# Key 0's far queries by a contraction of one row, in banded attention

**Trace summary.** One profiled execution on the slowest core, in us unless ns is written; L12 is line 12 of the kernel. 1 busy time (PEld: TensorE's weight loads), 2 busy tenths in 40 slices (PEclk: granted clock), 3 DMA queues, 4 the chain that ended last, 5 costly groups with the idle time before them and its releaser, 6 DMA issues. The chain is left out here.

```text
span 2525.2 us, 38276 instructions
## 1 busy us (share of the span) xinstructions
PE 2265.8 (90%) x12822; PEld 1053.2 (42%) x12822; DVE 1549.1 (61%) x3524; ACT 1181.6 (47%) x1893; POOL 365.4 (14%) x457
## 2 busy tenths in 40 slices
PE   5899999957999999953799999999999967999998
PEld 3233333335777777732322222222222214666665
DVE  5877777536333333268888888888888505555555
ACT  3355655613344334310247777777777732222221
POOL 4134334331000000033300000000000011000000
PEclk8799999978999999976679999999999987999999
DMA  5322222120000000000501211211111010000000
GB/s 133 97 46 53 59 48 51 24 72 1 1 0 0 0 0 0 1 0 0 157 2 23 42 23 26 42 23 26 38 26 26 6 59 0 5 4 4 8 4 9
DMA packets 52726, 71.96 MB, mean 28 GB/s; under 512 B 20912, under 2 KB 39296, under 8 KB 48000
## 3 DMA queue, kind: packets, MB, share of 16 engines
q1 hardware_dynamic: 52608, 70.36, 11.6%
HBM read 52.97 MB, written 15.25 MB: 27 GB/s over the span
## 5 line engine op out<-in xcount | busy, mean ns | idle before, releaser
L671 DVE TENSOR_REDUCE att_negmax<-att_one 128x1 f32<-128x1024 f32 x512 | 603.3, 1220 | 126.8 <-PE att_one L498 126.6
L498 PE MATMUL att_st<-in_q,in_k 96*128 96x512 bf16 x1024 | 393.4, 387 | 12.8 <-ACT att_prob L626 4.9
L1478 PEld LDWEIGHTS moe_py<-moe_down,moe_hidden 128*128 128x128 f32 x3200 | 377.7, 192 | 62.6 <-issue 62.6
L498 PE MATMUL att_one<-in_k,in_q 96*128 96x512 bf16 x1024 | 361.9, 399 | 22.6 <-DVE att_negmax L671 14.1
L1478 PE MATMUL moe_py<-moe_down,moe_hidden 128*128 128x128 f32 x3200 | 378.9, 275 | 0.0
L626 ACT ACTIVATE HT<-att_st 128x512 f32<-128x512 f32 x512 | 279.8, 597 | 151.9 <-PE att_st L498 151.9
L626 ACT ACTIVATE att_prob<-att_st 128x512 f32<-128x512 f32 x512 | 278.0, 597 | 93.1 <-PE att_st L498 93.1
L1540 ACT ACTIVATE moe_hidden<-moe_pa,cols 128x512 f32<-128x512 f32 x256 | 176.2, 688 | 251.6 <-PE moe_pa L1468 250.8
L1583 DVE SCALAR_TENSOR_TENSOR moe_acc<-moe_py,moe_gch,moe_acc 128x128 f32<-128x128 f32 x480 | 135.2, 345 | 248.8 <-PE moe_py L1478 247.8
L498 PEld LDWEIGHTS att_st<-in_q,in_k 96*128 96x128 bf16 x1024 | 97.6, 97 | 430.4 <-ACT att_prob L626 191.0
L1468 PE MATMUL moe_pa<-HT,moe_up 128*128 (+1 forms) x576 | 261.7, 597 | 5.6 <-ACTq L1521 4.6
(11 more groups left out here) (243 smaller groups left out, 2243.8 us busy)
## 6 DMA issues: line engine op xcount, KB each, us to landing
in_q<-parts SPq DMA_DIRECT2D x48, 193.5 KB
in_k<-parts SPq DMA_DIRECT2D x48, 193.5 KB
in_q<-parts SPq DMA_DIRECT2D x48, 192.0 KB
in_k<-parts SPq DMA_DIRECT2D x48, 192.0 KB
parts<-OT SPq DMA_DIRECT2D x24, 258.0 KB, 6.6
parts<-OT SPq DMA_DIRECT2D x24, 256.0 KB, 4.5
att_recip<-rsum SPq DMA_DIRECT2D x128, 32.0 KB
X<-in_L_attn_x SPq DMA_DIRECT2D x4, 512.0 KB, 6.1
```

Source lines behind the costliest of these rows:

```text
L498: last = pe.matmul(dst[:, c:c + n], left[:, j, r * P:(r + 1) * P], right[:, j, t0:t0 + n], start=True, stop=not masks, skip_group_check=True)
L671: dve.tensor_reduce(negmax[buf][:, k:k + 1], one[k % 2][:, 0:width(r)], AX.X, ALU.max, negate=True).then_inc(one_free, 1)
L1478: last = pe.matmul(py[e % NB][:, t, :], hidden[:, e % NB, f, t * P:(t + 1) * P], down[:, e, f, :], start=f == 0, stop=f == FB - 1)
```

**Old kernel.**

| what | value |
| --- | --- |
| median of 3 runs | 2527.27 us (2514.5 to 2528.46) |
| the profiled execution | 2526.93 us |
| its span | 2525.2 us, granted TensorE clock 0.939 |
| PE busy | 2265.8 us, 90% |
| DVE busy | 1549.1 us, 61% |
| ACT busy | 1181.6 us, 47% |
| POOL busy | 365.4 us, 14% |
| banded attention, first to last score product | from 56.9 us to about 509 us |

**Computes.**

```python
def _attend_mask(T):
    idx = jnp.arange(T)
    dist = jnp.abs(idx[:, None] - idx[None, :])
    attend = dist <= WINDOW          # WINDOW = 128
    glb = idx < N_GLOBAL             # N_GLOBAL = 1
    return attend | glb[:, None] | glb[None, :]

logits = jnp.einsum('bhqd,bhkd->bhqk', q, k) * SCALE
logits = jnp.where(attend[None, None, :, :], logits, -jnp.inf)
weights = jax.nn.softmax(logits, axis=-1)
out = jnp.einsum('bhqk,bhkd->bhqd', weights, v)
```

**Change tried.** Queries from 256 on (from 512 on in the second run of columns) take only row 0 of the value tile and of the exponentials: a contraction over one partition. The mask product over key tile 0 stays for queries 128 to 255 alone. The columns below `near` keep the contraction over 128 rows. The scratch tensor `parts` has another order of dimensions (for both layers), its rows in SBUF come in another order, and the keys' three loads of 24 rows are one load of 72.

```diff
--- before.py
+++ after.py
@@ -292,7 +292,7 @@
 
 
     NBUF = 3
-    QK_LOADS = 16 * (2 * PARTS + 1)
+    QK_LOADS = 16 * (PARTS + 2)
     STORES = 16 * 2 * PARTS
 
     def __init__(self, nc, M, ctx, name, layer):
@@ -311,8 +311,8 @@
         self.qk_in = [sem(f"qk_in{i}") for i in range(n)]
         self.parts_out = [sem(f"parts_out{b}") for b in range(B)]
         self.cleaned = sem("cleaned")
-        self.qparts = self.parts[0].rearrange("b g d i h t -> (b g) i d (h t)")
-        self.kparts = self.parts[1].rearrange("b g d i h t -> (b g) (d i) (h t)")
+        self.qparts = self.parts[0].rearrange("b g i (d h) t -> (b g) i d (h t)", d=HD)
+        self.kparts = self.parts[1].rearrange("b g i (d h) t -> (b g) (i d) (h t)", d=HD)
 
     def staged(self, b, n):
 
@@ -337,7 +337,7 @@
 
         for n in ns:
             for i in range(PARTS):
-                sp.dma_start(self.parts[n, b].rearrange("g d i h t -> i (g d) h t")[i],
+                sp.dma_start(self.parts.rearrange("n b g i r t -> n b i g r t")[n, b, i],
                              self.staged(b, n)[:, i].rearrange("p t c -> p (t c)")).then_inc(self.parts_out[b], 16)
 
     def load(self, sp, v, s):
@@ -349,10 +349,10 @@
         def flat(t, a, b):
             return t[a:b].rearrange("r h t c -> r (h t c)" if self.banded else "r h t -> r (h t)")
         for i in range(PARTS):
-            rows = slice(PARTS * HD * i, PARTS * HD * (i + 1))
-            sp.dma_start(flat(self.Q[s], rows.start, rows.stop),
-                         self.qparts[v, i].unsqueeze(1).broadcast_to([HD, PARTS, columns])).then_inc(self.qk_in[s], 16)
-            sp.dma_start(flat(self.K[s], rows.start, rows.stop), self.kparts[v]).then_inc(self.qk_in[s], 16)
+            sp.dma_start(flat(self.Q[s], PARTS * i * HD, PARTS * (i + 1) * HD),
+                         self.qparts[v, i].unsqueeze(0).broadcast_to([PARTS, HD, columns])).then_inc(self.qk_in[s], 16)
+        sp.dma_start(flat(self.K[s], 0, KROWS),
+                     self.kparts[v].unsqueeze(0).broadcast_to([PARTS, PARTS * HD, columns])).then_inc(self.qk_in[s], 16)
         maxima = flat(self.Q[s], KROWS, KROWS + PARTS).rearrange("r (h c) -> r h c", c=2 * self.block)
         zeros = self.zero3[:].unsqueeze(1).broadcast_to([PARTS, G * NT // 2, 2 * self.block])
         sp.dma_start(maxima, zeros).then_inc(self.qk_in[s], 16)
@@ -848,11 +848,11 @@
                     dst = st[w % 2][:, n, :]
                     keys = K[buf][:, j, r, 0:P]
                     if r == 0:
-                        pe.matmul(dst, keys, Q[buf][:, j, 4 * half:4 * half + 4, 0:P],
-                                  start=True, stop=False, skip_group_check=True)
-                        c = P if half == 0 else 0
-                        last = pe.matmul(dst[:, c:], M["identB"][:], M["row0"][:, half * HALF + c:(half + 1) * HALF],
-                                         start=False, stop=True, skip_group_check=True)
+                        last = pe.matmul(dst, keys, Q[buf][:, j, 4 * half:4 * half + 4, 0:P],
+                                         start=True, stop=half == 1, skip_group_check=True)
+                        if half == 0:
+                            last = pe.matmul(dst[:, P:2 * P], M["identB"][:], M["row0"][:, P:2 * P],
+                                             start=False, stop=True, skip_group_check=True)
                     else:
                         a, b = window(r)
                         queries = Q[buf][:, j, a:b, :].rearrange("p t c -> p (t c)")
@@ -872,14 +872,20 @@
                     pe.wait_ge(prob_ready, NW * u + last_wave(0) + 3)
                 elif lo == window(r)[0]:
                     pe.wait_ge(masked, SELECTS * u + min(2 * r, SELECTS))
+                near = max(lo, min(hi, window(r)[1]))
                 for j in range(G):
-                    if r == 0:
-                        weights = wide[:, j, lo * P:hi * P]
-                    else:
+                    rows = o[32 * j:32 * j + HD + 1]
+                    if r == 0 and near > lo:
+                        last = pe.matmul(rows[:, lo * P:near * P], value(u, r, j), wide[:, j, lo * P:near * P],
+                                         start=True, stop=False, skip_group_check=True)
+                    elif r:
                         a = lo - window(r)[0]
-                        weights = prob[:, slot(r), j, a:a + hi - lo, 0:P]
-                    last = pe.matmul(o[32 * j:32 * j + HD + 1, lo * P:hi * P], value(u, r, j), weights,
-                                     start=r == 0, stop=False, skip_group_check=True)
+                        last = pe.matmul(rows[:, lo * P:hi * P], value(u, r, j), prob[:, slot(r), j, a:a + hi - lo, 0:P],
+                                         start=False, stop=False, skip_group_check=True)
+                for j in range(G if r == 0 else 0):
+                    last = pe.matmul(o[32 * j:32 * j + HD + 1, near * P:hi * P], value(u, r, j)[0:1],
+                                     wide[0:1, j, near * P:hi * P], start=near == lo, stop=False,
+                                     skip_group_check=True)
                 if r < 2 and (lo, hi) == runs(r)[-1]:
                     last.then_inc(prob_free, 1)
 
@@ -1807,7 +1813,7 @@
 
         M["XT"] = M["OT"][:, 0:B, :]
         for layer, block in ((0, BLOCK), (1, P)):
-            M[f"parts{layer}"] = nc.dram_tensor(f"parts{layer}", [2, B, UPB, HD, PARTS, G, NT * block], BF16,
+            M[f"parts{layer}"] = nc.dram_tensor(f"parts{layer}", [2, B, UPB, PARTS, 32, NT * block], BF16,
                                                 kind="Internal").ap()
         M["rsum"] = nc.dram_tensor("rsum", [NU, G, T], F32, kind="Internal").ap()
         M["passed"] = nc.alloc_semaphore("passed")
```

**Estimate beforehand.** The prediction took TensorE to set the banded attention's pace, busy 46.3 of 50 us. Per unit, 1.3 us less 0.20 left 1.1, cut by a fifth to 0.9; 16 units save 14 us, giving 2513 us, range 2500 to 2526.

**After the run.** New time over old: 1.0635, so slower.

| | before | after |
| --- | --- | --- |
| median | 2528.04 us | 2686.79 us (2674.3 to 2694.14, 5 runs) |
| ratio, 95% interval | | 1.0635 [1.0597, 1.0672] |
| span of the profiled run | 2525.2 us | 2685.1 us |
| granted TensorE clock, mean | 0.939 | 0.902 |
| PE busy | 2265.8 us | 2290.8 us |

The profile's page of the changed kernel begins with the busy times; its DMA lines give packets, megabytes and the share of 16 engines' time.

What follows compares the result with a forecast made beforehand.

Steps and rivals of the forecast that it cites:

- two DMA issues fewer per load: Merged key load saves two DMA issues per load; only loads ahead of each attention stage are exposed, under 1 us each way.
- Layer 1's attention was to stay as it is: Layer 1's attention, like the experts, was forecast to stay as it is.
- inside the band's units loads weren't to be exposed: Banded attention: only loads ahead of each attention stage were taken as exposed, under 1 us each way.
- one-row products that don't overlap: Banded attention: four heads' one-row value products run one after another, about 3 us more a unit, 45 in all, giving 2560 us.
- 1.3 us of mask products per unit: Each banded attention unit: mask products fall from 1.56 us to 0.24, so 1.3 us of TensorE time leave.
- 0.2 for the split group: Each banded attention unit: splitting one 512-column group of eight value instructions into two of 256 adds at most 0.20 us.
- a fifth for VectorE: Mask-product waves: VectorE needs 1.24 us for two score tiles, so a fifth comes off 1.1 us, leaving 0.9 a unit.

**Why the prediction was wrong.**

**The main cause.** The time rose by 6.35% because the rewritten stores and loads of the attention inputs ran on 3 or 4 DMA engines instead of 8 to 16. The change reordered the dimensions of the DRAM tensor between them and put a broadcast in front; that left the bytes as they were and made the outermost sizes 3 and 4. With the transfers and the scratch tensor put back and the rest of the change kept, the kernel took 2510.65 us, 0.9947 of before; with the new transfers alone, and all products as before, it took 2651.88 us, 1.0501 of before.

**How the engines show.** From 60 to 80 us of the changed kernel nothing but transfers ran, and the DMA share was 0.23 of 16 engines, 3.7 of them, at 88 GB/s; before, the same 20 us showed 0.79, 12.6 engines, at 222 GB/s. The packet count says it again. Of the 4-byte packets there were 9136 before and 7024 after, and of every other size as many as before. Take one extra packet per transfer and engine, and 16, 8 and 12 engines for the 48 stores, 96 query loads and 96 key loads of before: 768 + 768 + 1152 = 2688. After, with 4, 3 and 3 engines for 48, 96 and 32: 192 + 288 + 96 = 576. The difference is 2112, exactly that of the queue's 52608 and 50496 packets. Three more mixtures of narrow and wide transfers had counts of 51648, 51264 and 52224, each the one that this reckoning gave beforehand. The Trainium skill, "DMA: Bandwidth & Descriptors", section "Why a DMA increments its semaphore by 16 and not by 1", states that a DMA is split over the largest number of engines up to 16 that divides the slowest size above 1 of both access patterns. The counts agree with that rule: 128 rows against 32 give 16, 24 against 8 give 8, 24 against 24 give 12, 128 against 4 give 4, and 24 or 72 against 3 give 3.

**The step that failed.** The prediction priced the rewritten transfers as two DMA issues fewer per load, of which only those ahead of each attention stage are exposed, "under 1 us each way". It counted the issues alone, gave the reordered stores no term at all, and didn't look at the outermost sizes of the access patterns. That term measured 120.7 us at the two stage starts: 69.8 in layer 0 and 50.9 in layer 1. Two more steps fell with it. Layer 1's attention was to stay as it is, but both layers share the scratch tensor's code. And inside the band's units loads weren't to be exposed, but TensorE waited for one 13 times, 17.9 us in all, and these units took 59.8 us more than with the TensorE part of the change alone (463.9 against 404.1). The strongest case that was named for a slower kernel, one-row products that don't overlap, didn't happen: eight of them took 1.04 us, as eight full ones did. Its price of 3 us a unit was therefore never tested.

**How the stage starts grew.** All these transfers are issued by one queue in program order. In layer 0 the last six stores took 25.0 us to issue instead of 3.8, and the small transfers of the row maxima, for which the first scores of the band wait, are behind them in the queue: they were issued at 146.2 us instead of 81.8.

**What the stores and the loads did, each.** With stores of outer size 4 and loads of 8 the kernel took 2578.29 us in a single execution, 68 more than with the TensorE part alone; by the traces 69 of 71 us were at the stage starts, where four batches of stores stand between the projection and the first waves. With loads of outer size 3 and the stores of before it took 2581.74 us, 71 more, of which 49 were in the band's units and 20 at the stage starts. The two starts lose 120 us when stores and loads are both narrow, which is 31 more than 69 and 20; what makes these 31 us was not isolated. With stores of outer size 128 and loads of 8, by another order of the scratch tensor that keeps 32 rows together, it was back at 2510.6 us, so the place of the rows in DRAM isn't the cause of the stores' part. The loads were late with the scratch tensor of before too, so it isn't the cause of theirs. For the loads, the order in which rows are read changed with the outer size in every run.

**Late loads and the clock.** In the units a load has about twelve of a unit's 18 waves (a wave is the scores of one key tile for two heads) to arrive in. On 3 engines that was not enough, by 1.23 us in one typical unit. The load waits come to 17.9 us, but the narrow transfers cost 59.8 us in the units. The rest goes with the clock. With 11 of the 13 load waits TensorE fell to 1.2 GHz for some 7 to 10 us: a score tile of 387 columns took 0.53 instead of 0.34 us, and a part of a unit that takes 5.04 us at 2.4 GHz took 7.94. Over the units the mean granted clock was 0.88, against 0.99 with the TensorE part alone. The split of the 59.8 us between waits and clock is a reading of the trace and wasn't isolated. With the old products the same transfers cost only 10.6 us in the units, with load waits of 2.0 us and a mean clock of 0.97; TensorE then had 1.2 us more work per unit to cover the load. So the part that made TensorE faster made the narrow loads dearer, by 49 us.

**The TensorE part.** Its mechanism was right: fewer mask columns, and one-row products at the price of full ones. The prediction counted 1.3 us of mask products per unit less 0.2 for the split group, took off a fifth for VectorE, and came to 14 us. The stretch of a unit that holds the mask products, from the score tile ahead of them to the values of key tile 0, took 8.59 instead of 9.90 us; the values of key tile 0 with their neighbours took 2.78 instead of 2.66. That is 1.19 us a unit, 19.0 in all. In the profiled runs the 16 units took 20.3 us less, which includes a stretch at the lower clock at 376 us of the kernel before, with none there in the other; by the medians the whole kernel took 15.6 us less. The fifth for VectorE wasn't needed, as TensorE's waits for the reducer were 18.0 us instead of 18.3, so it is partly luck that 14 lies so near to 15.6.

**What to carry to other kernels.**

A reordered DRAM tensor or a broadcast in front can change how many DMA engines a transfer runs on, with the same bytes and fewer instructions; so compare the outermost sizes of both sides of every touched transfer before and after. Here stores on 16 engines with loads on 8 lost nothing (2510.6 us), and 3 or 4 engines lost the 159 us. Where a change rewrites transfers beside arithmetic, price each part by itself, and ask what a faster engine leaves of the time that hides its loads. A stage start shows it at once: a DMA share of 0.23 with nothing else running is four engines, not a slow memory; a packet of a load took less time than before, not more (0.31 against 0.55 us).

**What the runs showed of the hardware.**

With fewer engines in use each engine was faster: the median 8256-byte packet of a load, from 160 to 500 us of each trace, took 0.31 us with every load on 3 engines, 0.41 us with every load on 8, and 0.55 us with queries on 8 and keys on 12. By these medians 3 engines move 9.6 packets per microsecond and 8 engines 19.6, an estimate that takes an engine's packets one after another: half the rate on three eighths of the engines.

A contraction of one row in float32 took as long as one of 128 rows: 0.61 us for eight instructions of 256 columns against 0.62, and 1.04 for 512 columns in both.

The clock answered to short waits, and not in the same way each time. A wait of 0.82 us for the maxima, alone, stands in nearly every unit. In the kernel with the TensorE part alone the clock stayed at 1.00 through it until the last unit. In the kernel before, it fell once, at 376 us, behind such a wait. In the changed kernel a load wait of 1.13 to 1.79 us stands about 2 us ahead of it; the clock fell in 11 of these 13 pairs, in eight of them at the load wait or within 0.4 us of its end, and stayed up in two, whose load waits were 1.27 and 1.13 us. One of 1.19 us was enough elsewhere, so the length alone does not decide it. What does is not settled here.
